# Row maxima of two cross-attentions read from on-chip query parts, with block-diagonal keys

### Which function is being tuned?

```python
def _L0_xcond_ref(x_q, x_kv, t_vec, ...):
    q = (xq @ Wq + bq).reshape(B, Lq, nh, dh)
    kv = (xkv @ Wkv + bkv).reshape(B, Lkv, 2, nh, dh)
    scores = jnp.einsum('bqhd,bkhd->bhqk', q, k) / jnp.sqrt(jnp.float32(dh))
    attn = jax.nn.softmax(scores, axis=-1)
    out = jnp.einsum('bhqk,bkhd->bqhd', attn, v).reshape(B, Lq, H)
    return x_q + (out @ Wp + bp)

def _L1_xcond_ref(...):
    # x = x + gate_a * self_attention(modulate(ln(x)))
    ...
    # the second cross-attention, of the same form as the first:
    c_attn_w = jax.nn.softmax(jnp.einsum('bhqd,bhsd->bhqs', q_c, k_c) * scale, axis=-1)
    c_attn_out = jnp.einsum('bhqs,bhsd->bhqd', c_attn_w, v_c)
    x = x + c_attn_out
    # x = x + gate_m * mlp(modulate(ln(x)))
    ...
```

### What was edited?

The maxima no longer read the fetched stack. They read the group's query parts, hi and lo of all four heads in 128 rows, from the buffer that ScalarE and VectorE write, against a block-diagonal form of the keys that holds the four heads' keys in 308 columns: a tile takes one product of three matmuls in place of four matmuls. The diagonal tiles, two of [128, 4, 2, 308], are zeroed once by GpSimd and filled for each batch element by eight DMAs. The stack serves the scores alone: four buffers, not five, fetched three groups ahead. Queries run four groups ahead, not eight. Exponentials are kept in a ring of six heads, not two buffers of four. A write of query parts waits for the maxima of two groups before. To make room, other tiles move in memory, with their waits: preparation's weights, the order in which the MLP's weight pieces take their places, the steps that a stage starts of the next one, and for the first batch element the self-attention's projections use two output buffers, not three.

```diff
-    FETCH, MAX, ROWS = 4, 3, 2
+    LEAD, MAX, ROWS = 4, 3, 2
+    HEADS_KEPT = 6
...
+        self.diagonals = [k.at(f"{name}_key_diagonals{i}", [P, G, 2, GH * S], o, F32R) for i, o in enumerate(at["diagonals"])]
...
-        for n in range(self.lead):
-            yield from braid(s.query(n), quarter(n))
-            if n == self.loads_after:
-                loads()
-        yield from s.maxima(0)
-        yield from braid(s.maxima(1), after(1, s.max_rows(0)))
-        yield from braid(s.maxima(2), after(1, s.max_rows(1)))
+        for n in range(2):
+            yield from braid(s.query(n), quarter(n))
+        s.load_diagonals(0)
+        weave(s.fetch(0))
+        weave(s.fetch(1))
+        yield from braid(s.query(2), s.maxima(0), quarter(2))
+        yield from braid(s.query(3), s.maxima(1), s.max_rows(0), quarter(3))
+        weave(s.fetch(2))
+        s.load_keys(0)
+        s.load_values(0)
+        yield from braid(s.maxima(2), s.max_rows(1))
+        s.load_diagonals(1)
         for n, (b, g) in enumerate(SEQ):
...
-            if n + self.FETCH < LAST:
-                s.fetch(n + self.FETCH)
+            if g == 2 and b + 2 < B:
+                s.load_diagonals(b + 2)
...
             yield from braid(s.attend(n), asking, asking if g >= 2 else None,
+                             after(1, s.fetch(n + 3)) if n + 3 < LAST else None,
                              s.maxima(n + self.MAX) if n + self.MAX < LAST else None,
...
+            src = k_src[:, :, b * S:(b + 1) * S].rearrange("s (g h p) t -> h p g s t", h=GH, p=HD)
+            for h in range(GH):
+                for s in range(2):
+                    e.dma_start(raw(self.diagonals[b % 2][h * HD:(h + 1) * HD, :, s, h * S:(h + 1) * S]), src[h, :, :, s]).then_inc(
+                        self.d_loaded.sem(b), 16)
...
         def maxima(n):
             b, g = SEQ[n]
-            pe.wait_ge(*self.q_fetched(n))
-            pe.wait_ge(*self.k_loaded(b))
+            pe.wait_ge(*self.q_lo(n))
+            pe.wait_ge(*self.d_loaded(b))
+            out, diagonals = k.outs[n % 2], self.diagonals[b % 2]
             for t in range(NT):
...
-                for h in range(GH):
-                    mm = e.matmul(k.bank[:, bk, h * SP_:(h + 1) * SP_], self.q[n % 5][0:ST, h, t * P:(t + 1) * P],
-                                  self.keys[b % 2][0:ST, g * GH + h, :], start=True, stop=True)
-                mm.then_inc(self.smax.sem, 1)
+                whole(product(e, k.bank[:, bk, 0:GH * S], [(out[:, 0, r], out[:, 1, r], diagonals[:, g, 0, :],
+                                                            diagonals[:, g, 1, :])])).then_inc(self.smax.sem, 1)
...
         def attend(n):
             b, g = SEQ[n]
+            pe.wait_ge(*self.q_stacked(n))
             pe.wait_ge(*self.rows_put(n))
...
             o, before = k.two_outs.take(("query", self.name, n), self.q_stored(n))
             act.wait_ge(*self.q_product(n))
+            if n >= 2:
+                act.wait_ge(*self.smax((n - 2) * NT + NT - 1))
...
-            if n >= 2:
-                act.wait_ge(*self.summed(n - 2))
-            else:
-                for done in self.freed_p:
-                    act.wait_ge(*done)
             for h in range(GH):
                 i = n * GH + h
+                if i >= self.HEADS_KEPT:
+                    act.wait_ge(*self.summed((i - self.HEADS_KEPT) // GH))
+                else:
+                    for done in self.freed_p:
+                        act.wait_ge(*done)
                 act.wait_ge(*self.score(i))
-                e.activation(self.p[n % 2][:, h, :], k.bank[0:S, self.scores.of["score", i], :], ACT.Exp,
+                e.activation(self.p[:, i % self.HEADS_KEPT, :], k.bank[0:S, self.scores.of["score", i], :], ACT.Exp,
                              scale=SCALE).then_inc(self.exp.sem, 1)
```

More of the change, by code:

```diff
@@ L24 @@
 ST_MAX = ST + 2
-SP_ = S + 1
 CT = B * S
@@ L458, in place @@
         self.rstd = at("prepare_rstd", [P, TT], A_WIDE + 192)
[L459 to L465, removed]
+        self.kst = [at(f"prepare_key_parts{i}", [P, 2, HALF], s_at(96) + i * 8 * HALF, F32R) for i in range(3)]
+        small = OUTS + 10 * KB
+        self.cond_T = at("prepare_silu_cond_columns", [P, KC, HD], s_at(116.875))
+        self.mod_rows = [at(f"prepare_modulation_rows{i}", [P, P], small + i * 512) for i in range(2)]
+        self.gate_cols = at("prepare_gate_columns", [P, 2, 2, KC, B], small + 1024)
+        self.gate_turned = at("prepare_gates_turned", [P, P], small + 1536)
+        self.bias_chunks = at("prepare_bias_chunks", [N_BIAS, P], s_at(112))
         self.mod_early = [at(f"prepare_mod_weights{i}", [P, KC, D], PARTS + i * 8 * KB) for i in range(2)]
-        self.mod_late = at("prepare_mod_weights_late", [P, KC, D], s_at(96))
+        self.mod_late = at("prepare_mod_weights_late", [P, KC, D], s_at(108.875))
         self.w_keys = {1: k.pair("prepare_w_keys1", [P, KC, D], s_at(64), s_at(72)), 0: k.pair("prepare_w_keys0", [P, KC, D], s_at(0), s_at(8))}
@@ L522, in run @@
         yield from braid(s.values(0), modulations(2, 3), some(10, following))
[L523 to L526, removed]
+        yield from braid(s.context(1), some(4, following))
+        yield from braid(some(9, following), splits(0, 0, 2 * G))
+        yield from s.keys(1)
+        yield from s.values(1)
     def late(self, s):
@@ L940, in place, with set_freed @@
         self.q = [k.at(f"{name}_query_stack{i}", [ST_MAX, GH, N], s_at(o), F32R) for i, o in enumerate(at["q"])]
[L941 to L944, removed]
+        self.keys = [k.at(f"{name}_key_stack{i}", [ST_MAX, NH, S], o, F32R) for i, o in enumerate(at["keys"])]
+        self.diagonals = [k.at(f"{name}_key_diagonals{i}", [P, G, 2, GH * S], o, F32R) for i, o in enumerate(at["diagonals"])]
+        self.v = [k.at(f"{name}_values{i}", [S, D], s_at(at["v"] + 2 * i)) for i in range(2)]
+        self.bias_tile = k.at(f"{name}_projection_bias", [P, D], OUTS + 8 * KB)
+        self.p = k.at(f"{name}_exponentials", [S, self.HEADS_KEPT, N], s_at(at["p"]))
         self.w_q = k.pair(f"{name}_w_q", [P, KC, D], s_at(at["w_q"]), s_at(at["w_q"] + 8))
         self.w_p = k.pair(f"{name}_w_p", [P, KC, D], s_at(at["w_p"]), s_at(at["w_p"] + 8))
-    def set_freed(self, parts=(), q=((), (), (), (), ()), kvb=(), p=(), o=(), wide=(), rows=(), negated=(), x=(), context=()):
-        self.freed_parts, self.freed_q, self.freed_kvb, self.freed_p = parts, q, kvb, p
+    def set_freed(self, parts, q, keys, diagonals, v, bias, p, o, wide, rows, x, context, negated=()):
+        self.freed_parts, self.freed_q, self.freed_p, self.freed_v, self.freed_bias = parts, q, p, v, bias
+        self.freed_keys, self.freed_diagonals = keys, diagonals
         self.freed_o, self.freed_wide, self.freed_rows, self.freed_negated, self.freed_x = o, wide, rows, negated, x
@@ L954, in query_ring @@
     def query_ring(self, n):
-        return self.first_products if n < self.lead else self.products
+        return self.first_products if n < 2 else self.products
     def add_query_weights(self, *freed):
@@ L1028, in run @@
                 side.append(after(1, some(3, beside)))
-            m = n + self.lead
+            m = n + self.LEAD
             asking = s.query(m) if m < LAST else None
@@ L1056, in load_keys @@
                     sp.wait_ge(*done)
-                for done in self.freed_kvb:
+            if b < 2:
+                for done in self.freed_keys[b]:
                     sp.wait_ge(*done)
-                e.dma_start(self.bias_tile[:], self.bp.partition_broadcast(P)).then_inc(self.bias_loaded.sem, 16)
-            sp.wait_ge(*self.key_ones(2 * min(b, 1) + 1))
-            if b >= 2:
+            else:
                 sp.wait_ge(*self.score(((b - 2) * G + G - 1) * GH + GH - 1))
@@ L1064, in load_keys, with load_diagonals @@
             for r, s in ((0, 0), (1, 0), (2, 1)):
-                e.dma_start(raw(self.keys[b % 2][r * HD:(r + 1) * HD, :, 0:S]), src[s]).then_inc(self.k_loaded.sem(b), 16)
+                e.dma_start(raw(self.keys[b % 2][r * HD:(r + 1) * HD, :, :]), src[s]).then_inc(self.k_loaded.sem(b), 16)
+        def load_diagonals(b):
+            if b == 0:
+                for done in self.context_stored[0]:
+                    sp.wait_ge(*done)
+            if b < 2:
+                sp.wait_ge(*self.diagonal_zeros(b))
+            else:
+                sp.wait_ge(*self.smax(((b - 2) * G + G - 1) * NT + NT - 1))
+            src = k_src[:, :, b * S:(b + 1) * S].rearrange("s (g h p) t -> h p g s t", h=GH, p=HD)
[3 more added lines that the diff above has]
+                        self.d_loaded.sem(b), 16)
         def load_values(b):
@@ L1070, in load_values @@
                     sp.wait_ge(*done)
+                for done in self.freed_v + self.freed_bias:
+                    sp.wait_ge(*done)
+                e.dma_start(self.bias_tile[:], self.bp.partition_broadcast(P)).then_inc(self.bias_loaded.sem, 16)
             if b >= 2:
```

(75 more changed lines are left out.)

62 lines of the change are left out of this document (31 added, 31 removed).

### Where does the old version spend its time?

The page is one execution under the profiler, slowest core; times in us unless marked ns, Lnnn a source line. Parts: engine busy times, 40 slices in busy tenths (PEclk is TensorE's granted clock), DMA queues, the critical chain, the costliest instruction groups (busy, mean ns, idle before and its releaser), DMA issues. The chain is left out here.

```text
span 2688.9 us, 32715 instructions
## 1 busy us (share of the span) xinstructions
PE 2475.8 (92%) x12304; PEld 1733.0 (64%) x12304; DVE 1384.7 (51%) x2467; ACT 1028.0 (38%) x1831; POOL 575.8 (21%) x321
## 2 busy tenths in 40 slices
PE   6689899899998889999998889998999999999998
PEld 5576666568886344444444466665578888888887
DVE  4446655554445777777777556564543222222221
ACT  2524443342331455555554334333433222333231
POOL 2001111110000356666665401110110000000100
PEclk9778989899998899999999979998899999999999
DMA  6476676555556455555463477556352011101110
GB/s 225 127 191 184 192 215 178 154 164 181 183 184 181 115 129 127 150 131 131 119 152 91 140 177 204 158 163 163 105 168 75 0 56 55 55 8 48 55 40 16
DMA packets 242795, 349.15 MB, mean 130 GB/s; under 512 B 42499, under 2 KB 90715, under 8 KB 242638
## 3 DMA queue, kind: packets, MB, share of 16 engines
q1 hardware_dynamic: 241470, 343.21, 45.2%
q0 software_dynamic: 1168, 3.85, 0.4%
HBM read 228.73 MB, written 116.69 MB: 128 GB/s over the span
## 5 line engine op out<-in xcount | busy, mean ns | idle before, releaser
L1750 DVE TENSOR_REDUCE negated_max<-banks 128x1 f32<-128x512 f32 x512 | 331.4, 676 | 143.6 <-PE banks L1815 143.4
L1914 ACT ACTIVATE self_exponentials<-banks 128x512 f32<-128x512 f32 x512 | 286.6, 594 | 283.8 <-PE banks L1836 125.3
L1716 POOL TENSOR_TENSOR self_exponentials<-self_exponentials,self_exponentials 128x2048 f32<-128x2048 f32 x64 | 302.4, 4726 | 231.8 <-ACT self_exponentials L1914 231.8
L2115 PE MATMUL banks<-mlp_w_down_hi,out_parts 128*128 128x512 f32 x1024 | 333.7, 389 | 0.1
L2071 DVE TENSOR_TENSOR out_parts<-wide,out_parts 128x512 fp32r<-128x512 f32 x128 | 92.3, 721 | 372.3 <-ACT out_parts L2144 372.3
L1836 PE MATMUL banks<-self_query_stack,self_key_stack 98*128 98x512 f32 x512 | 235.8, 462 | 29.6 <-ACT self_exponentials L1914 23.1
L2134 ACT ACTIVATE wide<-banks,bias_columns 128x512 f32<-128x512 f32 x128 | 88.3, 690 | 427.3 <-PE banks L390 427.3
L1836 PEld LDWEIGHTS banks<-self_query_stack,self_key_stack 98*128 98x128 f32 x512 | 98.1, 192 | 218.5 <-ACT self_exponentials L1914 175.8
L1815 PE MATMUL banks<-self_key_stack,self_query_stack 96*128 96x512 f32 x512 | 207.6, 412 | 16.3 <-DMA self_key_stack<-k_parts_self 7.9
L334 POOL TENSOR_SCALAR norm_rstd<-norm_mean_var 128x4 f32<-128x4 f32 x32 | 8.7, 272 | 981.6 <-DVE norm_mean_var L313 981.4
L2115 PEld LDWEIGHTS banks<-mlp_w_down_hi,out_parts 128*128 128x128 f32 x1024 | 192.2, 188 | 40.4 <-DVE x_rows L1210 0.5
(11 more groups left out here) (201 smaller groups left out, 5405.0 us busy)
## 6 DMA issues: line engine op xcount, KB each, us to landing
L_query_stack<-q_parts_L SPq DMA_DIRECT2D x96, 256.0 KB, 5.8
x<-x_rows SPq DMA_DIRECT2D x24, 1024.0 KB, 4.9
norm_x<-x SPq DMA_DIRECT2D x24, 1024.0 KB, 7.3
self_query_stack<-q_parts_self SPq DMA_DIRECT2D x96, 256.0 KB, 4.0
self_key_stack<-k_parts_self SPq DMA_DIRECT2D x96, 256.0 KB, 6.2
x_rows<-x SPq DMA_DIRECT2D x24, 1024.0 KB, 5.9
cross_query_stack<-q_parts_cross SPq DMA_DIRECT2D x96, 256.0 KB, 5.7
q_parts_L<-out_parts SPq DMA_DIRECT2D x32, 512.0 KB, 3.2
```

What stands on the lines that cost most here:

```text
L1716: e.tensor_tensor(self.p[kt - 1][:], self.p[kt - 1][:], self.p[kt][:], ALU.add).then_inc(self.paired.sem, 1)
L1750: e.tensor_reduce(k.nm[n % 2][:, h * NT + t:h * NT + t + 1], k.bank[:, self.max_banks.of["max", i], :], AX_X, ALU.max, negate=True).then_i ...
L1914: e.activation(self.p[kt][:, h, :], k.bank[:, self.scores.of["score", i], :], ACT.Exp, scale=SCALE).then_inc(self.exp.sem, 1)
L2115: mm = e.matmul(bank, l, w, start=j == 0 and q == 0, stop=j == JC - 1 and q == 2)
```

### How fast was the old version?

| what | value |
|---|---|
| time, median of 3 runs | 2688.05 us (2682.69 to 2695.44) |
| the profiled execution, its own time | 2690.8 us |
| span in the profile | 2688.9 us |
| granted TensorE clock, mean | 0.939 |
| PE busy | 2475.8 us (92%) |
| DVE / ACT / POOL busy | 1384.7 / 1028.0 / 575.8 us |
| DMA moved | 349.15 MB in 242,795 packets, 42,499 of them under 512 B |

### What happened to the run time?

The edit saved 1.0% of the run time.

The changed kernel takes 2663.04 us (median of 4 runs, 2657.36 to 2666.31) against 2690.70 us for the kernel before beside it. The ratio is 0.9898, interval 0.9873 to 0.9923: faster by 27.7 us. The forecast was 2625 us, faster by 63, with 2570 to 2690 as the range: the way was right and the time lies in the range, but the gain is less than half of what was forecast.

What follows compares the result with a forecast made beforehand. TensorE was taken to set the pace of the two cross-attention stages, yet still stop. Gains of 30 and 45 us less losses of 12 and 8 made 55 net of 2688, plus another 8: 2625 us, between 2570 and 2690.

Steps and rivals of the forecast that it cites:

- The stop's removal: Cross-attention stages: about 30 of 36.5 us of TensorE's waits for the query stack go, and 45 us of low clock return.
- priced each microsecond at the lower clock at a half: Cross-attention stages: low-clock stretches cost about half their length, together some 104 us, of which 45 us would come back.
- The wider maxima: Maxima tiles: three 308-column matmuls take 0.41 us against 0.37 for four of 78, 12 us more over 256 tiles.
- The new waits: First diagonals, zeroed and loaded by eight DMAs, and queries four groups ahead, not eight: about 8 us of new waits.
- The fewer steps without query work: At each stage's end fewer steps are left without query work: another 8 us gained.
- The rival, query parts made only one step ahead: Maxima: 64 groups each stop 1 us for query parts, clock stays low, about 2730 us; chance of slower 0.10.

### Why the gain was right in its sign and less than half as large

The change made the kernel faster by 27.7 us (2690.7 to 2663.0, ratio 0.9898). The forecast was 63. Two things made the gain: the maxima no longer stop for the fetched query stack, and they are taken by wide matmuls, with which the clock was higher. Taking away only the stop, in the old order, was worth 36 us (ratio 0.9865). Making the maxima of three wide matmuls instead of four narrow ones was worth another 17 us on top of that (2653.2 to 2636.6), and 24 alone (0.9912). The rest of the change, its shorter lead, starts and order, then gave 26 us back (2636.6 to 2663.0), and that is why so little was left.

**The stop's removal, put at 75 us (30 of waits, 45 of clock): this is the step that failed most, and it measured 36.** The 36.5 us of waits for the stack did vanish. But with only that removed, other waits of TensorE grew by 21 us, for the residual rows (8.1 to 16.2), the reductions of the maxima (8.3 to 12.1), the normalisation (13.1 to 14.3), idle time for which the profile shows nothing that was waited for (2.3 to 6.4) and the keys (3.9, new), and idle time fell by 16.0 us, not 30. Busy time, with the same matmuls, fell by 20.7 us as the clock rose, not by 45. The forecast had priced each microsecond at the lower clock at a half. Measured, the mean clock went from 0.939 to 0.951, which is 328 to 260 us at the lower of the two levels, and the 68 us less gave 20.7 us of busy time: 0.30 a us. The Trainium skill, in "TensorE: Matmul & The Clock Gate", section "Terms", prices time at the lower clock at that time times the share of pulses left out, a half here. By that rule, as an estimate, the 68 us would be 34; TensorE's busy time does not bear it out. Part of the difference is that TensorE also waits at the lower clock: in the kernel before it was busy for 273 of the 327 us that the trace has there, with the stop gone for 222 of 257.

**The wider maxima, put at 12 us of loss: the sign was wrong.** The tile does take 0.42 us where four narrow matmuls take 0.36, about as was worked out. But the matmul behind four narrow ones holds its place for 0.28 to 0.32 us, and behind three wide ones for 0.23, so tile and follower cost the same: 0.64 and 0.68 against 0.65 and 0.66 us. The forecast had looked at the tile alone. The Trainium skill, in "TensorE: Matmul & The Clock Gate", section "Back-to-back issue gap", says that the spacing of matmuls is set by weight load and matmul together. The trace agrees in that a matmul of 78 columns takes 0.09 us in a row of four, where its columns alone would take an estimated 0.035 by the 0.23 us of 512 columns. At the lower clock the two forms also come out level (0.71 and 0.49 us for tile and follower against 0.78 and 0.43). What was won went with the higher clock: with the stop gone 0.951 became 0.961 and busy time fell by 19.7 us; with the stop left in, 0.939 became 0.954 and it fell by 22.2. That the shape of the maxima raises the clock is shown by these two pairs; why it does is not.

**The new waits, put at 8 us for the first diagonals and the shorter lead: 26 us came.** The changed kernel has the same busy time as the old order with stop removed and wide maxima (2434.8 and 2435.4 us), and 24 us more idle time. Some 17 of the 26 go with the chain that gives the projections their residual base: store the rows, load the base, add the bias on GpSimd. Leaving out its loads and adds for all but the first batch element, and with them the residual of the other seven, is worth 16 us in the kernel before, 17 in the old order with stop removed and wide maxima, and 35 in the changed kernel; the intervals leave 3 to 32 us for the difference of the last two. The one place where the trace shows why is the end of the first cross-attention: the normalisation of the next stage stands behind the base on GpSimd, TensorE stops for 9.3 us, and the matmuls behind the stop run at the lower clock (0.63 us instead of 0.39). Without the chain that stop is not there. The first diagonals were waited for 13.8 us (10.1 and 3.7), and ahead of the two loops, where that is, TensorE stands idle 11 us longer than in the old order with stop removed and wide maxima, with the chain or without it. The other 9 of the 26 us are within the intervals and weren't settled; the shorter lead was not tried alone, nor the ring of six heads or the moves in memory.

**The fewer steps without query work, put at 8 us of gain,** weren't tried alone either. The queries did move into the stages: what stands ahead of the first value sums got 16.8 us shorter (193.9 to 177.1), and the first cross-attention's loop got 1.6 us longer in spite of its higher clock.

**The rival, query parts made only one step ahead, each of 64 groups stopping 1 us for them,** didn't come about: the maxima wait for them 14 times, 0.6 us at the longest, 8.8 us in all.

That the sign came out right owes something to luck. The gain of the wide maxima, which the forecast had as a loss, made up for about half of what the other terms fell short by. With its 12 us of loss in place of the 17 us of gain, 36 less 12 less 26 would have been no gain at all.

### What carries over to other kernels?

The length of a wait is no price. Take the wait away alone, in the old order, and see what stands up behind it, before a sum is built on it: here 36.5 us of waits were worth 16 us of idle time. A cheap matmul is priced together with the one behind it, from start to second start. A helper engine whose program puts an early job (the next normalisation) behind a late one (adding a base that has just been loaded) ties the two together, and a new order can make that dearer: here it made one stop of 9.3 us, and the whole chain went from 16 us to 35.

### What did the runs show of the hardware?

A microsecond less at the lower clock gave 0.30 us of busy time when the stop went (68 us, 20.7), 0.36 with the wider maxima behind that (0.951 to 0.961, 54 us, 19.7) and 0.27 with the wider maxima alone (0.939 to 0.954, 83 us, 22.2), not 0.5. In this kernel three matmuls of 312 columns behind each other left the mean clock higher than four of 78 columns at about equal cost in time: 0.954 against 0.939 with all else left as it was. At full clock a matmul of 78 columns costs 0.09 us in a row of four, one of 312 columns 0.14, and one of 512 columns 0.23.
